# Writing a softmax square in overwriting order, and summing two y events at once

## The edit

The memset that clears the 16 x 16 block, and the add that folds the wrapped rows onto it, are gone. Instead, a scaled write fills the whole block with what a transposed, strided view of the exponentials holds there, and the band is written over it afterwards. That view runs beyond the exponentials for positions that the band overwrites, so exponentials and scores become halves of one tile. The wait for the previous square's store moves from the clear to the new write. The y sums of events 0 and 1, 2 and 3, and so on, become one reduction of 1,024 numbers; an event without a partner keeps 512. The first tile's softmax keeps its own code.

```diff
-        scores = sb("scores", [128, PAIRS])
-        expd = sb("expd", [128, PAIRS])
+        soft = sb("soft", [128, 2 * PAIRS])
+        expd, scores = soft[:, 0:PAIRS], soft[:, PAIRS:2 * PAIRS]
...
-                wait(dve, s_z, at - 1)
+                wait(dve, s_z, at - at % 2)
...
             def y_sum(t, j):
-                row, at = YROWS * j, YEVENTS * t + j
+                n = j % 2 + 1
+                at, row = YEVENTS * t + j, TILE * t + YROWS * (j - j % 2)
                 dve.wait_ge(s_ymul, at + 1)
-                nc.vector.tensor_reduce(zT[:, TILE * t + row:TILE * t + row + YROWS],
-                                        ytmp[:, at % 2, :].rearrange("p (b i) -> p b i", i=LOWER),
-                                        axis=AX, op=ALU.add).then_inc(s_z, 1)
+                nc.vector.tensor_reduce(zT[:, row:row + n * YROWS],
+                                        ytmp[:, 0:n, :].rearrange("p h (b i) -> p (h b) i", i=LOWER),
+                                        axis=AX, op=ALU.add).then_inc(s_z, n)
...
-            beyond = AP(tensor=square, offset=SQUARE + half, ap=[[WIDE * FIELDS, 128], [1, SHIFTS], [FIELDS, SHIFTS]])
+            ring_end = AP(tensor=soft, offset=(SHIFTS - 1) * FIELDS + half,
+                          ap=[[2 * PAIRS, 128], [1 - FIELDS, SHIFTS], [FIELDS, SHIFTS]])
...
-                if u > 0:
-                    dve.wait_ge(s_square_out, 16 * u)
-                    nc.vector.memset(wrapped, 0.0).then_inc(s_clear, 1)
...
                 if u > 0:
-                    dve.wait_ge(s_clear, u)
-                    scaled(band, expd[:, :].rearrange("p (s i) -> p s i", i=FIELDS)).then_inc(s_band, 1)
+                    dve.wait_ge(s_square_out, 16 * u)
+                    scaled(wrapped, ring_end).then_inc(s_band, 1)
                     dve.wait_ge(s_band, u + 1)
-                    nc.vector.tensor_tensor(wrapped, wrapped, beyond, ALU.add).then_inc(s_square, 1)
+                    scaled(band, expd[:, :].rearrange("p (s i) -> p s i", i=FIELDS)).then_inc(s_square, 1)
                     return
...
-                if k - 1 in Y_SLOTS[t]:
+                if k - 1 in Y_SLOTS[t] and y_event(t, k - 1)[1] % 2 == 1:
                     y_sum(*y_event(t, k - 1))
...
             def scores_out(u):
                 act.wait_ge(s_scores, (QUADS * tiles + part) // 2)
-                wait(act, s_exp, u)
+                wait(act, s_square, u)
```

More of the change, by code:

```diff
@@ L187, in field_attention_tower @@
         s_inv = sem("s_inv")
-        s_clear = sem("s_clear")
         s_band = sem("s_band")
@@ L468, in _ @@
                          ap=[[WIDE * FIELDS, 128], [FIELDS, SHIFTS], [1, SHIFTS]])
-            beyond = AP(tensor=square, offset=SQUARE + half, ap=[[WIDE * FIELDS, 128], [1, SHIFTS], [FIELDS, SHIFTS]])
+            ring_end = AP(tensor=soft, offset=(SHIFTS - 1) * FIELDS + half,
+                          ap=[[2 * PAIRS, 128], [1 - FIELDS, SHIFTS], [FIELDS, SHIFTS]])
+            band = AP(tensor=square, offset=FIELDS, ap=[[WIDE * FIELDS, 128], [FIELDS, SHIFTS], [FIELDS + 1, FIELDS]])
             def softmax_max(u):
@@ L492, in softmax_scale @@
                 if u > 0:
-                    dve.wait_ge(s_clear, u)
-                    band = AP(tensor=square, offset=FIELDS,
-                              ap=[[WIDE * FIELDS, 128], [FIELDS, SHIFTS], [FIELDS + 1, FIELDS]])
-                    scaled(band, expd[:, :].rearrange("p (s i) -> p s i", i=FIELDS)).then_inc(s_band, 1)
+                    dve.wait_ge(s_square_out, 16 * u)
+                    scaled(wrapped, ring_end).then_inc(s_band, 1)
                     dve.wait_ge(s_band, u + 1)
-                    nc.vector.tensor_tensor(wrapped, wrapped, beyond, ALU.add).then_inc(s_square, 1)
+                    scaled(band, expd[:, :].rearrange("p (s i) -> p s i", i=FIELDS)).then_inc(s_square, 1)
                     return
```

## What the kernel has to compute

```python
# 512 examples, 33 gathered fields of 128 numbers each: e[512, 33, 128]
row, col = np.triu_indices(33, k=1)              # 528 pairs
inner = e[:, row] * e[:, col]
fm = relu(einsum('bpd,ad->bpa', inner, attn_W) + attn_b)
scores = einsum('ba,bpa->bp', gnn_feature, fm)
attn = softmax(scores, axis=1)
attn_output = einsum('bp,bpd->bd', attn, inner) * 100.0
h = concatenate([gnn_feature, attn_output, gnn_feature], axis=1)
h = relu(h @ W_top1 + b_top1); h = relu(h @ W_top2 + b_top2)
y = h @ W_top3
```

## Baseline

| what | before |
|---|---|
| time, median of 3 runs (lowest to highest) | 628.2 us (628.13 to 628.28) |
| the profiled execution's own time | 628.15 us |
| its span | 626.3 us |
| PE busy | 601.2 us (96%) |
| DVE busy | 570.2 us (91%) |
| ACT busy | 515.8 us (82%) |
| chain that ended last, by engine | PE 71%, issue 13%, DVE 12% |
| stretches of it carried by DVE and issue | about 271 to 338 us, 415 to 481 us, 563 to 573 us |
| DVE busy in the slices 285 to 305 and 305 to 325 us | 19.69 and 19.58 of 20 us |

### Its profile

One profiled execution on the slowest core, in us unless ns is written; L12 is line 12 of the kernel. 1 busy time (PEld: TensorE's weight loads), 2 busy tenths in 40 slices (PEclk: granted clock), 3 DMA queues, 4 the chain that ended last, 5 costly groups with the idle time before them and its releaser, 6 DMA issues.

```text
span 626.3 us, 11735 instructions
## 1 busy us (share of the span) xinstructions
PE 601.2 (96%) x4689; PEld 436.5 (70%) x4689; DVE 570.2 (91%) x364; ACT 515.8 (82%) x621; POOL 229.4 (37%) x143
## 2 busy tenths in 40 slices
PE   2599999999999999999999999999999999999998
PEld 1267888877776777777766777777766777765765
DVE  4299999999999999999999999999999999999943
ACT  2389999999898988978899889978898878788641
POOL 6785788856888558888000000000000000000000
PEclk9989999999999999999999999999999999999999
DMA  2113111131113332121302000010002511002200
GB/s 63 50 30 121 58 36 30 36 116 59 35 31 110 104 116 65 38 71 30 140 2 77 22 22 23 22 43 1 2 0 77 157 43 43 22 2 86 63 37 13
DMA packets 44234, 32.81 MB, mean 52 GB/s; under 512 B 22867, under 2 KB 40534, under 8 KB 43670
## 3 DMA queue, kind: packets, MB, share of 16 engines
q1 hardware_dynamic: 39382, 15.03, 9.4%
q0 software_dynamic: 4800, 17.05, 8.2%
HBM read 20.98 MB, written 11.08 MB: 51 GB/s over the span
## 4 chain that ended last, share of the span: by engine, by line
PE 71%; issue 13%; DVE 12%; POOL 2%; ACT 1%; DMA 1%; DVEq 0%; ACTq 0%
PE pp L811 31%; PE pp L796 17%; PE pp L842 14%; DVE low L437 8%; PE pp L852 3%; POOL rows L353 2%; DVE prod L411 2%; PE pp L762 2%; PE pp L885 1%; PE pp L901 1%; DVE zT L462 1%; ACT fm L658 1%; ACT high L650 0%; PE pp L911 0%; PE pp L770 0%
## 5 line engine op out<-in xcount | busy, mean ns | idle before, releaser
L658 ACT ACTIVATE fm<-pp,attn_b_sb 128x512 f32<-128x512 f32 (+6 forms) x384 | 311.0, 852 | 70.8 <-PE pp L811 48.2
L411 DVE TENSOR_TENSOR prod<-emb 128x2112 f32<-128x2112 f32 (+2 forms) x128 | 301.7, 2358 | 29.8 <-ACT emb L596 18.6
L437 DVE TENSOR_TENSOR low<-prod,high 128x1536 fp32r<-128x1536 f32 (+1 forms) x128 | 220.0, 1719 | 5.0 <-ACT high L650 4.0
L369 POOL DMA_INDIRECT rows<-in_tbl_dram,ids_sb x99 | 181.9, 1837 | 51.9 <-issue 29.0
L650 ACT ACTIVATE high<-prod 128x1536 fp32r<-128x1536 f32 (+1 forms) x128 | 188.4, 1472 | 2.7 <-DVE prod L411 2.7
L811 PE MATMUL pp<-high,w_hi 128*128 128x512 f32 (+1 forms) x384 | 170.8, 445 | 0.0
L796 PE MATMUL pp<-prod,wT 128*128 128x288 f32 (+3 forms) x512 | 161.0, 437 | 5.5 <-DVE prod L411 4.3
L811 PE MATMUL pp<-low,w_hi 128*128 128x512 f32 (+1 forms) x384 | 149.7, 390 | 0.3 <-DVE low L437 0.3
L811 PE MATMUL pp<-high,w_lo 128*128 128x512 f32 (+1 forms) x384 | 148.9, 388 | 0.0
L796 PEld LDWEIGHTS pp<-prod,wT 128*128 128x128 f32 x512 | 91.6, 190 | 54.2 <-issue 27.3
L842 PE MATMUL pp<-fm,diag 128*32 128x264 f32 (+2 forms) x2560 | 127.8, 344 | 0.1
(11 more groups left out here) (81 smaller groups left out, 162.2 us busy)
## 6 DMA issues: line engine op xcount, KB each, us to landing
rows_scratch<-rows POOLq DMA_DIRECT2D x4, 2048.0 KB, 7.6
yrows<-rows_scratch SPq DMA_DIRECT2D x29, 256.0 KB
rows<-in_tbl_dram,ids_sb POOLq DMA_INDIRECT x132, 2.9
square_scratch<-square SPq DMA_DIRECT2D x4, 528.0 KB, 2.7
ymat<-square_scratch SPq DMA_DIRECT2D x116, 16.0 KB
rows<-in_W_top_dram SPq DMA_DIRECT2D x1, 768.0 KB, 5.7
emb<-rows_scratch SPq DMA_DIRECT2D x1, 768.0 KB, 8.9
square_scratch<-ytmp SPq DMA_DIRECT2D x1, 512.0 KB, 2.8
```

The source lines that it names most:

```text
L369: pool.indirect_dma_start(out=rows[:, f, :], out_offset=None, in_=tables[f], in_offset=bass.IndirectOffsetOnAxis(ap=ids_sb[:, t, f:f + 1], ...
L411: return nc.vector.tensor_tensor(o, a, b, ALU.mult)
L437: nc.vector.tensor_tensor(low[:, s, 0:YBANKS * sh.ycols].rearrange("p (c g i) -> p c g i", c=YBANKS, g=sh.rows), split_pairs(n), high[:, s ...
L658: return nc.scalar.activation(dst, src, ACT.Relu, bias=attn_b_sb[:, 0:1])
```

## Measured

About level: a run takes 0.2% less time than it did.

| what | before | after |
|---|---|---|
| median (lowest to highest) of 13 runs each | 628.13 us (627.28 to 628.28) | 626.67 us (626.10 to 627.09) |
| ratio, 95% interval | | 0.998 (0.9972 to 0.9989) |
| span of the profiled execution | 626.3 us | 624.6 us |
| DVE busy, instructions | 570.2 us, 364 | 566.9 us, 346 |

The kernel became faster by 1.46 us, 0.2%, by the medians. Runs of one kernel fall into two groups by TensorE's mean granted clock, 0.997 and 0.994 to 0.995, and within a group the change is worth only about 1.1 us (627.24 to 626.19 us, and 628.17 to 627.03 us; these times before are from the 30 runs made beside the experiments), so some 0.35 us of the 1.46 us come from how many runs fell into which group. Two lines of the page after: busy time by engine, and the chain that ended last by engine.

What follows compares the result with a forecast made beforehand. PE and DVE were taken as almost balanced, the chain mostly through PE, with DVE behind in three stretches. Softmaxes (1.05 us) and y sums (0.6 us) together save about 1.6 us, giving 626.7 us, range 625.5 to 628.1 us.

Steps and rivals of the forecast that it cites:

- Where the savings count: Three stretches where DVE falls behind, each ending with PE waiting for a product: savings there shorten the run, elsewhere stay hidden.
- The last softmax: The fourth softmax, after the last quad: PE is busy with the hidden layers beside it, so the saving brings nothing.
- 4.3 us of such waits: PE's waits for products, 2.6 us in one [rows 1]; nearly all of the saving was to lie inside them.
- The softmax's size: Softmaxes in DVE's stretches: without memset and fold, with the new write, about 0.35 us saved each, 1.05 us for three.
- The memset: At each softmax on DVE: it delays the next instruction by 0.19 us, which its removal saves.
- the new write: At each softmax's square: 256 numbers cost about 0.47 us, 0.40 us after overlapping its neighbour as the fold did.
- The pairs' sign: The y sums on DVE: a pair saves perhaps 0.1 us; about six of 14 lie in DVE's stretches, 0.6 us faster.
- The price of one sum: A y sum of 1,024 numbers on DVE takes 1.22 us, at 1.05 ns per number.
- The way to a slower time: A pair's sum holds DVE 0.54 us longer, stalling PE: 0.3 us at eight pairs, 629.5 us; slower by over 0.2%: 0.09.

## Afterwards

### Why the prediction was right, and where its sum was wrong

The forecast was 626.7 us, the median came out at 626.67 us. That the two meet is luck: two terms of the sum were wrong and made up for each other, and the median fell by more than the change is worth (1.46 against about 1.1 us). The main cause of the faster time is the new way of writing the softmax square: with it alone, and each y event summed by itself, the kernel took 626.51 us, 0.9978 of before (0.9967 to 0.9989). Summing two y events at once made it slower: alone, with the square as before, 628.99 us, 1.0014 of before (1.0005 to 1.0023). The forecast had 1.05 us saved by the square and 0.6 us by the sums; in the time between the maximum of the first softmax and that of the last, the square saved 1.56 us and the sums in pairs took 0.44 us of it back.

**Where the savings count.** The forecast said that DVE's savings shorten the run only where DVE has fallen behind and PE then waits for a product. The runs bear that out. In the second tile's loop the first two pairs of events lie where PE carries the chain, and they brought nothing: from the first maximum to the product of the fifth event it is 87.17 us before (180.28 to 267.45) and 87.19 us after (179.62 to 266.81). The last softmax, after the last quad, was forecast to bring nothing, and from the last maximum to the output copy on ACT it is 20.12 us before and after (604.45 to 624.57, 602.67 to 622.79). With the square alone, PE's waits for products from the first softmax on fell from 1.8 to 0.9 us, which is part of what it saved. One reading behind the step was wrong: the forecast counted 4.3 us of such waits as room for its savings, 2.6 us of it in one. That one ends at about 30 us, at the start of the run and in none of the stretches where DVE falls behind.

**The softmax's size.** The forecast was 0.35 us for each of three softmaxes, 1.05 us in all. The starts of the instructions show 0.56 us each, 0.28 us at the maximum and 0.28 us at the square; with the square alone the time between the first and the last maximum fell by 1.56 us. Two terms were too small. The memset was charged as the 0.19 us from its start to the next instruction, but the maximum ahead of it also hands over earlier without it: 0.61 us after its start, not 0.70 us. And the new write was charged in the fold's place, at 0.40 us beside a band of 0.78 us. In fact it stands in the band's place, where its end is waited for, at 0.49 us; the band stands last and holds the engine for 0.56 us only, exactly as long as the fold did.

**The pairs' sign.** This is the step that failed: "About six of the 14 pairs lie in DVE's stretches: 0.6 us." The price of one sum was right (1,024 numbers took a median of 1,210 ns, forecast 1.22 us), and the saving of a pair in such a stretch is 0.06 us, where 0.1 us was forecast. But to sum two events at once is also to do the first sum later. In the second and third tile's loops of 32 quads the sum of the event at quad 21 used to lie ahead of a low part that waits for ACT; without it DVE idles 0.78 us there instead of 0.18 us, and the sum costs 0.53 us in a later quad, where DVE sets the pace. With the sums in pairs alone, and an idle of open cause taken out, those two loops lost 0.46 and 0.45 us and the last one won 0.25 us. With that one pair taken apart in the full change, the time between the first and last maximum fell by 0.49 us; with the next pair, both of whose sums lie where DVE sets the pace, taken apart it did not fall.

**The way to a slower time.** The forecast's rival was a pair's sum that holds DVE 0.54 us longer at one point, at eight pairs for 0.3 us each, with the other gains mostly lost: 629.5 us. By its own terms the sum is 628.2 + 2.4 us, or 629.55 us with the softmaxes' 1.05 us taken off, so the 629.5 us keeps that gain and does not lose it. The mechanism was near: 0.53 us arrive at one point. The number was not: it counts at one pair in each of two loops, and what decides is not the length of the sum but whether its first half had a hole to itself before.

What stays open is 0.35 us of the 1.12 us that the full change saved between the maxima: before has an extra idle of 0.46 us ahead of one product that after has not, and other kernels have it elsewhere, or twice. The rest of the 1.46 us of the medians is not the change's work. It lies ahead of the first maximum, which came 0.66 us earlier in the trace after (179.62 against 180.28 us), with a granted clock of TensorE of 0.83 and not 0.66 in the stretch from 30 to 40 us. The kernel before has such runs too: in 11 of 30 its mean granted clock was that of the trace after, 0.997.

### What to carry to other kernels

Batching two small operations does not only save the fixed part of one: it moves the first of them to the time of the second, so look at which engine sets the pace at both places, and at idle time that the first one filled. Where two dependent operations stand in a row, try the short one first: in this kernel the first was exposed in full (0.49 us in place of 0.79 us), while the last one handed the engine on before its recorded end, after 0.56 us like the last one before the change. When two engines are nearly balanced, test the halves of a change one by one, since a total that comes out as forecast can hide a gain and a loss. And before tenths of a microsecond are put down to a change, compare what lies ahead of its first instruction: here the start of the run alone moved by up to 1.0 us.

### What the runs showed of the hardware

The fixed part of a VectorE operation is smaller in the schedule than in its duration. A sum of 512 numbers has a duration of 680 ns and one of 1,024 of 1,210 ns, which leaves 150 ns that do not grow; but from start to start a pair saved only 0.06 us. The Trainium skill's page "VectorE: DVE Perf Modes" (section on the TRN2 errata) has the measured fixed part of one operation as about 150 cycles, by an estimate from the page's 0.96 GHz 156 ns. The durations here agree with their 150 ns, and the steps between starts, with 60 ns, do not follow it.

The scaled writes, in 32-bit numbers from SBUF to SBUF with strides, cost about 1.1 ns per number from the shorter to the longer of the two. The tile square after (duration ns min/median/max, first and last start us, forms):

```profile
L485 DVE TENSOR_SCALAR square<-soft,inv_total x8: 453/599/752, 332.2 to 605.0; 128x256 f32<-128x256 f32 x4, 128x528 f32<-128x528 f32 x4
```

The shortest, of 256 numbers, takes 453 ns and the longest, of 528, takes 752 ns: 299 ns for 272 numbers more. The Trainium skill's page "VectorE: DVE Perf Modes" (section on the perf-mode tier table) gives `tensor_scalar` on 32-bit operands in SBUF the 2x mode, about 0.52 ns per number by an estimate from the page's clock; the strided writes of this kernel do not show that, and the measurement decides.
